# Perceiver layer on one core: order of the last query chunk and its hand-over to the key stage

### Which function is being tuned?

```python
q, kv = layernorm(x), ctx                      # (64,32,512), (64,257,512)
kv_c = kv @ W_kvc                              # 128 wide
q_c = q @ W_dq                                 # 192 wide
q_nope = (q_c @ W_uq) per head                 # 16 x 128
q_rope = rope((q_c @ W_qr) per head)           # 16 x 64
k_nope, v = kv_c @ W_uk, kv_c @ W_uv
k_rope = rope(kv_c @ W_kr)
scores = (q_nope.k_nope + q_rope.k_rope) / sqrt(192)   # only keys in [seg - 8, seg]
x = x + (softmax(scores) @ v) @ W_o
```

### Which lines change?

Four things are changed. In the last chunk the TensorE order becomes: rotary banks 0 and 1 with their tails at once, plain banks 0 to 3 with rotary banks 2 and 3 behind them, then a group as before, then rotary banks 6 and 7 with their tails at once and plain banks 8 to 11, then plain banks 12 to 15 alone. The split of image 0's context moves from the middle of the last chunk to its start. The queries of image 0 are loaded and split within the last chunk, into space of the query latents that are no longer read. The rotary queries have a new layout in DRAM: a store writes one run of 8 KB per row where it wrote sixteen of 512 B, and a load reads runs of 512 B where it read 1 KB. SyncE issues the last rotary stores ahead of the last plain store.

```diff
-        qr_d = nc.dram_tensor("qr_d", (R, 2, B, 8 * LQ), F32).ap()
+        qr_d = nc.dram_tensor("qr_d", (R, 2, 2, B, 4 * LQ), F32).ap()
+def load_queries(sp, qs, qn_l, qr_l, qn_d, qr_d, n, u):
+    for g in range(2):
+        sp.dma_start(qn_l[:, 256 * g:256 * g + 256], qn_d[g, :, bass.ds(n, 1), :].rearrange("p a n -> p (a n)")).then_inc(qs.qn_in[u], 16)
+    for d in range(2):
+        sp.dma_start(qr_l[64 * d:64 * d + 64, :].rearrange("r (w g n) -> r w g n", w=2, g=2),
+                     qr_d[:, :, :, bass.ds(n, 1), :].rearrange("r w g a n -> r w g (a n)")).then_inc(qs.qr_in[u], 16)
+def queries_high(act, qs, qn_l, qr_l, loads, u):
+    act.wait_ge(qs.qn_in[u], 2 * loads)
+    act.copy(qs.qn[:, u, 0, :], qn_l).then_inc(qs.qnh_s, 1)
+    act.wait_ge(qs.qr_in[u], 2 * loads)
+    act.copy(qs.qrt[:, u, :], qr_l).then_inc(qs.qrh_s, 1)
+def queries_low(pool, qs, qn_l, qr_l, m, u):
+    pool.wait_ge(qs.qnh_s, m + 1)
+    pool.tensor_tensor(qs.qn[:, u, 1, :], qn_l, qs.qn[:, u, 0, :].bitcast(F32), ALU.subtract).then_inc(qs.qnl_s, 1)
+    pool.wait_ge(qs.qrh_s, m + 1)
+    pool.tensor_tensor(qs.qrt[0:R, u, :], qr_l[0:R, :], qs.qrt[0:R, u, :].bitcast(F32), ALU.subtract).then_inc(qs.qrl_s, 1)
...
+    ql_or_qn = sb("latents_or_queries", [P, 4096], F32R)
...
-    ql = sb("ql", [P, CH, 2, 4 * P], F32R)
+    ql = qs.shared.rearrange("p (c k n) -> p c k n", c=CH, k=2)
...
+    first_qn, first_qr = cx[:, 0, 0:512], cx[:, 0, 512:1024]
...
+                def store_plain(c, g, h0, h1):
+                    sp.wait_ge(qn_cp, 16 * c + 8 * g + h1)
+                    sp.dma_start(qn_d[g, :, bass.ds(16 * c, 16), LQ * h0:LQ * h1],
+                                 qn_st[:, g, :, h0:h1].rearrange("p b h q -> p b (h q)")).then_inc(qn_out[g], 16)
+                def store_rotary(c, g):
+                    sp.wait_ge(qr_sum, 8 * c + 4 * (g + 1))
+                    for i in range(4):
+                        a, w = i // 2, i % 2
+                        sp.dma_start(qr_d[HR * a:HR * a + HR, w, g, bass.ds(16 * c, 16), :],
+                                     qr_st[HR * i:HR * i + HR, g].rearrange("p b j q -> p b (j q)")).then_inc(qr_out[g], 16)
...
                 store(0)
-                with sp.Fori(1, CH) as c:
+                with sp.Fori(1, CH - 1) as c:
                     store(c)
                 sp.wait_ge(k_in, 48)
+                for g in range(2):
+                    sp.wait_ge(qn_out[g], 16)
+                    sp.wait_ge(qr_out[g], 64)
+                sp.wait_ge(cxl_s, 1)
+                load_queries(sp, qs, first_qn, first_qr, qn_d, qr_d, 0, 0)
+                store_plain(CH - 1, 0, 0, 8)
+                store_rotary(CH - 1, 0)
+                store_rotary(CH - 1, 1)
+                store_plain(CH - 1, 1, 0, 8)
...
# GpSimd, last chunk
                         if isinstance(c, int) and c == CH - 1 and j == 4:
+                            queries_low(pool, qs, first_qn, first_qr, 0, 0)
+                        if isinstance(c, int) and c == CH - 1 and j == 0:
                             pool.tensor_copy(cxs[:, 0, :, :, LK:LK + 1], ident[:, 0:2 * DC].rearrange("p (a c n) -> p a c n", a=2, n=1))
...
# ScalarE, last chunk
-                        act.wait_ge(qn_done, 16 * c + k + 1)
-                        if isinstance(c, int) and c == CH - 1 and k == 4:
+                        if isinstance(c, int) and c == CH - 1 and k == 0:
                             act.wait_ge(cx_in[0], 16)
                             act.copy(cxs[:, 0, 0, :, 0:LK], cx[:, 0, :].rearrange("p (c n) -> p c n", c=DC)).then_inc(cxh_s, 1)
+                        if isinstance(c, int) and c == CH - 1 and k == 4:
+                            queries_high(act, qs, first_qn, first_qr, 16, 0)
+                        act.wait_ge(qn_done, 16 * c + k + 1)
...
# TensorE
+                def queries(c, first, plain, second, tail_first):
+                    for j in first:
+                        rotary_queries(c, j)
+                    if tail_first:
+                        for j in first:
+                            rotary_tail(c, j)
+                    for k in plain:
+                        plain_queries(c, k)
+                    for j in second:
+                        rotary_queries(c, j)
+                    for k in plain:
+                        plain_tail(c, k)
+                    for j in (*(() if tail_first else first), *second):
+                        rotary_tail(c, j)
+
+                for c in range(CH - 1):
                     for i in range(4):
+                        queries(c, range(2 * i, 2 * i + 2), range(4 * i, 4 * i + 4), (), False)
+                queries(CH - 1, (0, 1), range(0, 4), (2, 3), True)
+                queries(CH - 1, (4, 5), range(4, 8), (), False)
+                queries(CH - 1, (6, 7), range(8, 12), (), True)
+                queries(CH - 1, (), range(12, 16), (), False)
...
# key stage, GpSimd and ScalarE at its start
-                queries_low(0, 0)
+                context_low(1, 1)
                 pool.wait_ge(dist_s, 1)
                 pool.wait_ge(qn_out[1], 16 * (TILES // 4))
                 window(0)
-                context_low(1, 1)
...
-                queries_high(0, 16, 0)
                 distance(0, 0, 0)
                 context_high(1, 16, 1)
```

More of the change, by code:

```diff
@@ L189, in build @@
             feed_forward(nc, ctx, f, x_all, wt, wsc, out)
+Queries = namedtuple("Queries", "shared qn qrt qn_in qr_in qnh_s qnl_s qrh_s qrl_s")
+def load_queries(sp, qs, qn_l, qr_l, qn_d, qr_d, n, u):
[14 more added lines that the diff above has]
+    pool.tensor_tensor(qs.qrt[0:R, u, :], qr_l[0:R, :], qs.qrt[0:R, u, :].bitcast(F32), ALU.subtract).then_inc(qs.qrl_s, 1)
 def cross_attention(nc, ctx, e, x_mid, qn_d, qr_d, ident, wsum, x, ctxT, seg, Wkvc, Wkr2, Wdq, WuqT, WukT, WuvT,
@@ L210, in cross_attention @@
     cxs = area.rearrange("p (u a c n) -> p u a c n", u=2, a=2, c=DC)
+    ql_or_qn = sb("latents_or_queries", [P, 4096], F32R)
+    qs = Queries(ql_or_qn, ql_or_qn[:, 0:2048].rearrange("p (u a n) -> p u a n", u=2, a=2),
+                 ql_or_qn[:, 2048:3072].rearrange("p (u n) -> p u n", u=2),
+                 [sem("qn_loaded0"), sem("qn_loaded1")], [sem("qr_loaded0"), sem("qr_loaded1")],
+                 sem("queries_high"), sem("queries_low"), sem("rotary_queries_high"), sem("rotary_queries_low"))
     cx_in = [sem("context_loaded0"), sem("context_loaded1")]
@@ L217, in cross_attention, with query_stage @@
     with ExitStack() as qctx:
-        query_stage(nc, qctx, e, qn_d, qr_d, ident, wvo, wkvc, wkr, tk, iota, seg_i, identr, cx, cx_in, area, cxs, cxh_s, cxl_s, qn_out, qr_out,
+        query_stage(nc, qctx, e, qn_d, qr_d, ident, wvo, wkvc, wkr, tk, iota, seg_i, identr, cx, cx_in, area, cxs, cxh_s, cxl_s, qn_out, qr_out, qs,
                     x, ctxT, seg, Wkvc, Wkr2, Wdq, WuqT, WukT, WuvT, Wo, Wqr, tab_k, tab_q, tab_i)
     with ExitStack() as kctx:
-        key_stage(nc, kctx, e, x_mid, qn_d, qr_d, ident, wsum, wvo, wkvc, wkr, tk, iota, seg_i, identr, cx, cx_in, area, cxs, cxh_s, cxl_s, qn_out, qr_out,
+        key_stage(nc, kctx, e, x_mid, qn_d, qr_d, ident, wsum, wvo, wkvc, wkr, tk, iota, seg_i, identr, cx, cx_in, area, cxs, cxh_s, cxl_s, qn_out, qr_out, qs,
                   x, ctxT, Wffn, Sq, Sk, Sv, So)
-def query_stage(nc, ctx, e, qn_d, qr_d, ident, wvo, wkvc, wkr, tk, iota, seg_i, identr, cx, cx_in, area, cxs, cxh_s, cxl_s, qn_out, qr_out,
+def query_stage(nc, ctx, e, qn_d, qr_d, ident, wvo, wkvc, wkr, tk, iota, seg_i, identr, cx, cx_in, area, cxs, cxh_s, cxl_s, qn_out, qr_out, qs,
                 x, ctxT, seg, Wkvc, Wkr2, Wdq, WuqT, WukT, WuvT, Wo, Wqr, tab_k, tab_q, tab_i):
@@ L359, in _ @@
                     sp.dma_start(cx[:, u, :], ctxT[u]).then_inc(cx_in[u], 16)
+                def store_plain(c, g, h0, h1):
[8 more added lines that the diff above has]
+                                     qr_st[HR * i:HR * i + HR, g].rearrange("p b j q -> p b (j q)")).then_inc(qr_out[g], 16)
                 def store(c):
                     for g in range(2):
[L363 to L369, removed]
+                        store_plain(c, g, 0, 8)
+                        store_rotary(c, g)
                 store(0)
-                with sp.Fori(1, CH) as c:
+                with sp.Fori(1, CH - 1) as c:
                     store(c)
                 sp.wait_ge(k_in, 48)
+                for g in range(2):
[7 more added lines that the diff above has]
+                store_plain(CH - 1, 1, 0, 8)
                 for u in range(2):
@@ L713, in plain_tail, with key_stage @@
                               stop=True).then_inc(qn_done, 1)
-                for c in range(CH):
-                    for i in range(4):
[L717 to L727, removed]
+                def queries(c, first, plain, second, tail_first):
[13 more added lines that the diff above has]
+                for c in range(CH - 1):
+                    for i in range(4):
```

(21 more changed lines are left out.)

### What does the profiler show before the change?

How to read it: one execution, slowest core, us unless ns; L and a number is a source line. 1 busy time by engine, 2 the same in 40 slices (tenths; PEclk the granted TensorE clock), 3 DMA queues, 4 the chain that set the end, 5 groups by cost and what they waited for, 6 DMA issues and landing times. The chain is left out here.

```text
span 1291.6 us, 25536 instructions
## 1 busy us (share of the span) xinstructions
PE 1227.7 (95%) x8066; PEld 983.2 (76%) x8066; DVE 993.0 (77%) x2649; ACT 816.4 (63%) x1691; POOL 779.2 (60%) x607
## 2 busy tenths in 40 slices
PE   6999967899999999999999999879999997899998
PEld 5777746799999999999999998667788785444444
DVE  6656646877777777787777777399999997888885
ACT  5533327877787787777777876334555455566665
POOL 5223338988878878888788786045555454344342
PEclk9999988999999999999999999889999999999999
DMA  7526775444444444444444444341111110000000
GB/s 268 205 97 225 250 232 173 151 139 140 149 140 142 150 135 150 145 135 152 140 145 148 135 153 156 127 151 50 49 49 49 53 45 1 9 25 24 24 16 33
DMA packets 109448, 153.77 MB, mean 119 GB/s; under 512 B 8912, under 2 KB 83024, under 8 KB 107344
## 3 DMA queue, kind: packets, MB, share of 16 engines
q1 hardware_dynamic: 109392, 153.05, 36.5%
HBM read 119.46 MB, written 33.55 MB: 118 GB/s over the span
## 5 line engine op out<-in xcount | busy, mean ns | idle before, releaser
L1201 PE MATMUL ps<-wvo,yt 128*128 128x512 f32 x768 | 216.8, 408 | 2.0 <-DVE yt L948 2.0
L874 POOL TENSOR_TENSOR stage<-stage,rinv 128x1024 f32<-128x1024 f32 x64 | 121.3, 1895 | 95.5 <-ACT stage L1057 88.2
L1049 ACT ACTIVATE stage<-stage,nb 128x257 f32<-128x257 f32 x256 | 127.5, 500 | 71.7 <-DVE nb L962 71.7
L1201 PEld LDWEIGHTS ps<-wvo,yt 128*128 128x128 f32 x768 | 132.8, 190 | 21.8 <-DVE yt L948 2.6
L1649 PE MATMUL s_ps<-self_wqkv,s_xnt 128*128 128x512 f32 x576 | 144.3, 405 | 3.1 <-ACT s_xnt L1563 1.8
L857 POOL TENSOR_TENSOR queries_or_context<-cx,queries_or_context 128x1028 fp32r<-128x1028 f32 x63 | 138.5, 2198 | 0.1
L1649 PEld LDWEIGHTS s_ps<-self_wqkv,s_xnt 128*128 128x128 f32 x576 | 107.6, 191 | 30.2 <-ACT self_wqkv L1620 1.8
L1158 PE MATMUL ps<-kvt,qn 128*128 128x256 f32 x768 | 124.7, 285 | 2.5 <-POOL qn L868 2.5
L1158 PEld LDWEIGHTS ps<-kvt,qn 128*128 128x128 f32 x768 | 109.8, 191 | 8.6 <-POOL qn L868 3.3
L1134 PE MATMUL ps<-queries_or_context,wkvc 128*128 128x258 f32 x768 | 104.8, 287 | 10.6 <-PEq L318 10.6
L1797 POOL TENSOR_TENSOR f_hq<-f_h,negmagic 128x2048 bf16<-128x2048 f32 x15 | 54.0, 3598 | 96.9 <-ACT f_h L1898 96.9
(11 more groups left out here) (226 smaller groups left out, 3146.6 us busy)
## 6 DMA issues: line engine op xcount, KB each, us to landing
cx<-in_ctxT SPq DMA_DIRECT2D x64, 514.0 KB, 4.1
qn_d<-stage SPq DMA_DIRECT2D x8, 2048.0 KB, 6.4
stage<-qn_d SPq DMA_DIRECT2D x128, 128.0 KB, 2.3
stage<-qr_d SPq DMA_DIRECT2D x128, 128.0 KB, 2.7
stage<-in_Wffn SPq DMA_DIRECT2D x64, 192.0 KB, 2.8
stage<-in_Wffn SPq DMA_DIRECT2D x16, 768.0 KB, 4.6
qr_d<-ln_buf SPq DMA_DIRECT2D x32, 256.0 KB, 4.5
ln_buf<-in_x SPq DMA_DIRECT2D x16, 256.0 KB, 5.7
```

The lines of the kernel that those rows point to most:

```text
L874: pool.tensor_tensor(pr[:, u, :, 0:LM], pr[:, u, :, 0:LM], rinv[:, u, :].rearrange("p (a b) -> p a b", b=1).to_broadcast([P, 4, LM]), ALU. ...
L1049: last = act.activation(pr[:, u, g, :], pr[:, u, g, :], ACT.Exp, bias=nb[:, u, g:g + 1], scale=-1.0, accum_out=rsum[:, u, g:g + 1])
L1201: last = pe.matmul(CB, yt[:, ty, b, k, :], wvo[:, a, head(k), :], start=(k + i == 0), stop=(k == H - 1 and i == 2))
```

### How fast was the old version?

| what | value |
|---|---|
| time, median of 3 runs | 1293.56 us (1293.0 to 1294.42) |
| profiled execution, its own time | 1293.35 us |
| span of its trace | 1291.6 us |
| mean granted TensorE clock | 0.985 |
| PE busy | 1227.7 us (95%) |
| DVE busy | 993.0 us (77%) |
| ACT busy | 816.4 us (63%) |
| POOL busy | 779.2 us (60%) |
| stores of rotary queries | 32, 256 KB each, 4.5 us to landing |
| loads of rotary queries | 128, 128 KB each, 2.7 us to landing |

### What did the forecast say?

The prediction took the hand-over from query to key stage, not an engine's throughput, as the bound where the change acts. An earlier start (6.6 us) plus a shorter first slot (3.4 us) gave 10.0 us: 1283.5 us, range 1280.5 to 1287.5.

### Faster or slower?

The kernel needs nearly the same time, 0.32% less.

The changed kernel takes 1290.19 us (median of 7 runs, 1286.19 to 1292.84) against 1294.36 us of the kernel before (also 7 runs; the first three had given 1293.56): a ratio of 0.9968, with a 95% interval of 0.9953 to 0.9983. It is faster by 4.2 us where 10.0 were forecast, and the time lies above the forecast range.

The account below looks back on a forecast made before the run.

Parts of the forecast that it names:

- earlier start of the key stage: At the query-to-key seam: key stage starts near 181.7 instead of 188.32, 6.6 us earlier.
- shorter slot of image 0: First key-stage slot: 11.9 us falls to 7 or 8 at full clock; some 3.4 us kept.
- The idea that the transfers set the time: Transfers queued at the seam set the next slots: 1283-1286 us without last plain store, 1284-1287 us with early context.
- Removing the rotary chain from the end: End of query stage: last rotary sums end near 178.6, four stores take about 1.4 us, plain store comes last.
- The longer work on TensorE: Last query chunk: two more groups of tails and a wait for a plain bank add about 1.1 us.
- Long runs as cheaper stores: Last rotary stores: four long-run stores take about 1.4 us to issue, at a plain store's 0.35 us each.
- An idle time of 3 us keeps the full clock: At the seam: TensorE's clock stays full over 3 us idle; if it still drops, the gain is about 7 us.
- GpSimd's mask and the last store: Key stage's start: GpSimd can't write the first mask before the last plain store lands near 188; 3.4 us kept.
- The rival, rotary loads in pieces half as long: Key stage: rotary loads late by 0.3 us for each of 64 images, giving 1303 us; chance of slower 0.02.

### Why was the prediction wrong?

**The direction was right, the size not.** The forecast was 10.0 us faster (1283.5 us); the kernel became 4.2 us faster (1290.19 us against 1294.36). The sum was 6.6 us for an earlier start of the key stage, and 3.4 us kept of a shorter slot of image 0. In the traces the start gave 5.19 us and the slot 1.23 us (11.92 us before, 10.69 after), and the next two slots, for whose loads the sum had no term, took 4.59 us back.

**The step that failed, and the main cause: the forecast let the early start stand, but most of it was taken back in the next two slots, since the loads for images 1 and 2 are issued and moved behind the last stores.** In the traces, counted from one event in the third query chunk, the changed kernel starts image 1's latent keys 6.42 us earlier than the kernel before, and those of images 3 to 7 only 1.8 us earlier (2.06 us at the last image). In between ScalarE waits 1.99 us for image 1's queries and 2.79 us for image 2's context; the exponentials, VectorE's keys and TensorE follow in this order, and TensorE is idle for 4.65 us, where the kernel before had 1.75. With the last plain store (2 MB) left out and sent in an early chunk instead, both loads came some 4 us sooner, the stage started only 1.2 us sooner, and the lead over the kernel before at image 4 was 7.56 us instead of 1.83; that kernel took 1287.45 us. With image 2's context loaded ahead of the last stores the lead was 4.29 us, the time 1288.93 us, and ScalarE then waited for image 1's queries. Timed, the two gained 2.7 and 1.3 us on the changed kernel, less than their leads in the traces (5.7 and 2.5 us); the timed intervals overlap with the changed kernel's, narrowly for the first and widely for the second. That the backlog takes the early start back is shown in the traces; how many of the missing 5.8 us of the timed gain it takes is not settled. The idea that the transfers set the time was too hopeful in its own numbers: these two kernels took 1.5 and 1.9 us more than the slowest times that it forecast for them. With the old order of the last chunk put back the kernel took 1294.41 us and nothing of the gain was left; TensorE also stopped inside the chunk there, so the run doesn't weigh the order alone.

**What lies outside of the seam goes with the clock, and why is open.** Of the 2.6 us between the two profiled spans only 1.83 come from the seam. TensorE reached the counted event 1.38 us later than in the kernel before (0.85 to 2.44 us later in all seven traces of changed kernels), with the clock low for a time in 30 to 40 us in each of them (in the changed kernel the lag is 0.1 us up to 26 us and 1.4 at 40), and 2.15 us were won after image 4. Of these, 1.6 us are won where the kernel before ran at half clock, near 817 us (0.70 in 815 to 820, 1.00 in the changed kernel). The changed kernel with both the early context and the idle transposes had a low clock there too, and its lead stood at 3.94 us before and behind that place:

```profile
815.00:820.00 5.00, 5.00 (x17) 4.02 (x16) 1.42 (x5) 0.00 (x0) 0.56 (x1) 0.67 0.49 184
```

So in these traces both parts go with the moments at which the clock fell. There is one trace of the kernel before, so how often its clock falls at either place, and whether the change has a part in it, can't be said. The 4.2 us timed (2.2 to 6.1 by the interval) are more than the 1.8 to 2.1 us seen at the seam; the difference is open.

**Removing the rotary chain from the end: right in kind.** TensorE's idle time at the seam fell from 10.60 to 4.11 us. The start of the key stage was to come 6.6 us earlier; it came 5.19 us earlier, counted from the event in the third query chunk. The last rotary sums ended when they should (179.98, which is 178.60 in that count; 178.6 was forecast). Two terms were too small: four rotary stores with long runs were put at 1.4 us of issue and took 2.74, and the plain store behind them was put at 0.35 us and took 1.09, with the DMA engines busy all the time.

**The longer work on TensorE: about right.** It was put at 1.1 us; from the same event to TensorE's stop it took 28.84 us (151.56 to 180.40) against 27.54 (150.18 to 177.72), 1.30 more.

**Long runs as cheaper stores: right in sign, too small to carry the forecast.** Stores with 512 B runs moved 242 GB/s and those with 8 KB runs 240, both with the DMA engines full, so the transfer itself was no faster. With the old layout put back the kernel took 1291.56 us, 1.4 us more, though the timed intervals overlap, and the lead at image 4 was 0.83 us smaller: the last four rotary stores then took 3.60 us to issue instead of 2.74, and the key stage started 1.57 us later. Each of these stores reads 32 partitions, and each plain one 128. The Trainium skill, "SBUF — State Buffer", section "Door 1: The DMA port swizzle", says that 32 partitions reach 8 of the 16 ports that transfers use, and gives about 218 GB/s as their limit. By that rule the length of a run can't help, and the trace agrees in kind, not in the figure: 240 GB/s is some 10% over it, against 431 in a stretch with the plain store; the measured figure decides here. No run stored the rotary queries from 128 partitions, so that the 32 partitions are the limit is not tested.

**An idle time of 3 us keeps the full clock: wrong, and keeping it over the seam alone brought nothing.** The idle time was 4.11 us, and the clock fell about 2.3 us after TensorE had stopped (0.77 in 180 to 185), where in the kernel before it fell 4.5 us after. With the last plain store left out the idle time was 2.92 us, and the clock fell all the same, after TensorE had started again (0.79 in 183 to 186). The Trainium skill, "TensorE: Matmul & The Clock Gate", Part 1, says that the monitor behind the clock runs freely and doesn't start with the kernel, so the moment of a change varies. The three traces agree. Over 180 to 210 us the mean clock was 0.66 both before and after the change, so the change won no clock back there. When 26 idle transposes kept the clock full over the seam, the first slot was 9.12 us, 1.57 us shorter but not the 7 to 8 forecast for a full clock, and the kernel took 1290.04 us, as without them (1290.19): the next slot's idle time grew from 4.65 to 5.75 us as it waited for the context, and the clock was down by then (0.50 in 200 to 210).

**GpSimd's mask and the last store: the right transfer, the wrong waiter.** The forecast let GpSimd wait for the last plain store until 188 and so kept 3.4 us of the 4 to 5 that it gave the first slot, without a working for the 3.4. The store landed 9.5 us after its issue at 182.79, where the median of its kind before the change was 6.4, and GpSimd began the mask at 192.50. But VectorE didn't wait for it: it waited for TensorE's scores (194.05). What was late because of that store and cost time were the loads behind it, which the sum didn't have as a term; in the next slot the wait that ended last was ScalarE's for the context, not GpSimd's.

**The rival, rotary loads in pieces half as long: it didn't happen.** These loads landed in 2.8 us against 2.7, and the traces keep the same lead from image 3 to image 7 (1.83 to 1.82 us).

### What carries over to other kernels?

When a chain is taken off the end of a stage, the next stage's first loads may not land sooner by as much: add up the bytes that stand ahead of them in the queue, and look at what each in-order engine waits for in the first two or three iterations, not only at the start of the first. Here 2 MB fewer at the seam, or one load moved ahead of the last stores, raised the lead by 5.7 and 2.5 us, and a full clock over the seam by nothing. Runs of 8 KB instead of 512 B didn't make the stores of 32 partitions move more bytes per second.

### What did the runs show of the hardware?

- A store's issue can take SyncE longer with other stores under way: the same 2 MB store took 0.35 us with the rotary stores ahead of it already landed, 1.09 behind the last rotary stores, and 1.79 with short runs ahead of it. With the context of image 2 loaded early it took only 0.42, but the four rotary stores just ahead took 3.54 instead of 2.74: the sum is nearly the same (3.96 and 3.83).
- The clock fell around an idle time of only 2.92 us, when TensorE was already at work again (0.79 in 183 to 186, start at 183.75).
- With the DMA engines full, stores from 32 partitions moved 240 to 242 GB/s, with runs of 512 B and of 8 KB alike.
- Two kernels with nearly the same mean clock over the seam (0.78 and 0.77 in 180 to 210) differed by 5.7 us in their lead at image 4 (1.85 and 7.56).
